# A graph layer with a mixture of experts: expert shares by DMA, a gate one group ahead, and node-pass matmuls moved forward

## The edit

The table product that spreads the shares is gone. The shares go as 8 rows of 512 to DRAM, and come back by two broadcast loads, together 1 MB, into a `share` buffer on all 128 partitions. Gate, shared chunk, top two and shares of group i+1 are worked in step i. In the node pass, flag transposes and biases of the next group are put ahead on TensorE, and VectorE's first `aggregate` of the next group is put after the last `combine`.

```diff
+        def spread_shares(i, s):
+            width = sum(group_tiles(z, i))
+            sp.wait_ge(comb_ready, i + 1)
+            sp.dma_start(shares[s, :, 0:width], comb_T[:, 0:width]).then_inc(share_saved, 16)
+            wait_unless_first(sp, product_ready, HC * i)
+            sp.wait_ge(share_saved, 16 * i + 16)
+            for e in range(2):
+                sp.dma_start(share[e * HALF:(e + 1) * HALF, :, 0:width],
+                             shares[s].rearrange("(c e) n -> e c n", e=2)[e, :, 0:width].partition_broadcast(HALF)
+                             ).then_inc(share_loaded, 16)
...
                 load_x(i + 2, (r + 2) % 4)
             if next_group(z, i, 3):
                 load_z(i + 3, (r + 1) % 2)
+            spread_shares(i, r % 2)
             if not isinstance(i, int) or i > 0:
                 store(i - 1, (r - 1) % 4)
...
             def weigh(c):
                 dve.wait_ge(relu_ready, HC * i + c + 1)
-                dve.wait_ge(weights_spread, HC * i + c + 1)
+                dve.wait_ge(share_loaded, 32 * i + 32)
                 wait_unless_first(dve, hid_low_ready, HC * i + c - 1)
                 nc.vector.tensor_tensor(product[:, c % 2, 0:width], relu_out[:, c, 0:width],
-                                        spread_bank[:, 0:width], ALU.mult).then_inc(product_ready, 1)
+                                        share[:, c, 0:width], ALU.mult).then_inc(product_ready, 1)
```

The node pass:

```diff
@@ TensorE
-                if i + 1 < NG and tile == 2:
+                if i + 1 < NG and tile == 1:
                     flag_transposes(i + 1)
-                if i + 1 < NG and tile == len(tiles) - 1:
-                    for ahead in range(len(tiles_of(i + 1))):
-                        bias(i + 1, ahead)
                 add_z(i, tile)
                 if on_pool(tile):
                     add_square(i, tile - 1)
+                if i + 1 < NG and tile == 1:
+                    for ahead in range(len(tiles_of(i + 1))):
+                        bias(i + 1, ahead)
@@ VectorE
                 if tile + 1 < len(tiles):
                     aggregate(i, tile + 1)
-                elif i + 1 < NG:
-                    aggregate(i + 1, 0)
                 combine(i, tile)
             split_low(i)
+            if i + 1 < NG:
+                aggregate(i + 1, 0)
```

More of the change, by code:

```diff
@@ L115, in gnn_moe_kernel @@
     zbuf = nc.dram_tensor("zbuf", [z.NG * z.GN, z.D], F32, kind="Internal").ap()
+    shares = nc.dram_tensor("shares", [2, z.NE, z.GN], F32, kind="Internal").ap()
     with ExitStack() as ctx:
@@ L134, in gnn_moe_kernel @@
         with ExitStack() as scope:
-            experts(nc, scope, z, t, bank, ident, bn2_rows, ring, ew, zbuf, out)
+            experts(nc, scope, z, t, bank, ident, bn2_rows, ring, ew, zbuf, shares, out)
 def scan_and_edges(nc, scope, z, t, bank, ident, node_affine, attn_rows, bn1, bias_rows, ring, gsum):
@@ L1085, in __init__ @@
         self.expert_no = sb("expert_no", [P, z.GT, z.NE])
-        self.pick_expert = sb("pick_expert", [P, z.HC, P], F32R)
 def combine_nodes(nc, scope, z, t, bank, ident, node_affine, attn_rows, bias_rows, bn2_rows, ring, ew, gsum, zbuf):
@@ L1108, in combine_nodes @@
     iota_i = sb("iota_i", [P, GT, NE], I32)
-    pick = [sb(f"pick{k}", [COMB, HC, P]) for k in range(2)]
-    no_weight = sb("no_weight", [P, HC * P])
     g2, b2 = sb("g2", [P, DC]), sb("b2", [P, DC])
@@ L1287, in _ @@
                                 base=-3 * NE, pattern=[[0, 1]], channel_multiplier=1).then_inc(tables, 1)
[L1288 to L1296, removed]
         nc.gpsimd.memset(square_sum[:], 0.0).then_inc(pool_summed, 1)
@@ L1357, in _ @@
                 layernorm(i, tile)
-                if tile == len(tiles) - 1 and i + 1 < NG:
-                    transposed_flags(i + 1)
                 if tile > 0:
@@ L1363, in _ @@
                     square(i - 1, len(tiles_of(i - 1)) - 1)
+                if tile == 1 and i + 1 < NG:
+                    transposed_flags(i + 1)
             split_high(i)
@@ L1422, in split_low @@
                 dve.wait_ge(e_loaded, 16 * LOADS)
-                dve.wait_ge(tables, 4)
+                dve.wait_ge(tables, 3)
                 nc.vector.tensor_scalar(w_out[:, SH, :], w_out[:, SH, :], w_out_scale[:, 0:1], None, ALU.mult
@@ L1439, in split_low @@
             if i == W_OUT + CH + 1:
-                nc.vector.tensor_scalar(ew.pick_expert[:].rearrange("p c m -> p (c m)"), no_weight[:], 0.0, None,
-                                        ALU.mult)
                 o.then(nc.vector.tensor_copy(ew.expert_no[:], iota_i[:]))
-                o.then(nc.vector.tensor_tensor(ew.pick_expert[0:COMB], pick[0][:], pick[1][:], ALU.add))
         nc.vector.memset(flags[:, :, :, 4:], 0.0)
@@ L1447, in _ @@
         nc.vector.memset(ones2[:], 1.0)
-        nc.vector.memset(no_weight[:], 0.0)
         nc.vector.memset(z_late[:, LATE - 1, z.LAST_T - 1, :], 0.0)
@@ L1560, in in_fours, with experts @@
         step(i, i % 4)
-def experts(nc, scope, z, t, bank, ident, bn2_rows, ring, ew, zbuf, out):
+def experts(nc, scope, z, t, bank, ident, bn2_rows, ring, ew, zbuf, shares, out):
     def sb(name, shape, dt=F32):
@@ L1573, in experts @@
     w_in_high, w_in_low, w_out_high, w_out_low = ew.w_in_high, ew.w_in_low, ew.w_out_high, ew.w_out_low
-    b_hidden, expert_no, pick_expert = ew.b_hidden, ew.expert_no, ew.pick_expert
+    b_hidden, expert_no = ew.b_hidden, ew.expert_no
+    EXACT = COMB
     assert NG % 4 == 0
@@ L1591, in experts @@
     y_high, y_low = sb("y_high", [P, 2, DC, GN], F32R), sb("y_low", [P, 2, DC, GN], F32R)
-    logits_T = sb("logits_T", [NE, GN])
+    of_expert = sb("of_expert", [EXACT + NE, GN])
+    logits_T, comb_T = of_expert[0:NE], of_expert[EXACT:EXACT + NE]
+    share = sb("share", [P, HC, GN])
     top, top_at = sb("top", [P, GT, 8]), sb("top_at", [P, GT, 8], U32)
@@ L1597, in experts @@
     chosen = [sb(f"chosen{k}", [P, GT, NE]) for k in range(2)]
-    comb = sb("comb", [P, GT, NE])
     comb_high = sb("comb_high", [P, GT, NE], F32R)
     comb_in = sb("comb_in", [P, GT, P])
+    comb = comb_in[:, :, EXACT:EXACT + NE]
     shared_relu = sb("shared_relu", [P, GN])
@@ L1617, in experts @@
               "comb_ready"))
-    hidden_done, relu_ready, weights_spread, product_ready, hid_high_ready, hid_low_ready = map(
-        sem, ("hidden_done", "hidden_relu_ready", "weights_spread", "product_ready",
-              "hid_high_ready", "hid_low_ready"))
+    share_saved, share_loaded = sem("share_saved"), sem("share_loaded")
+    hidden_done, relu_ready, product_ready, hid_high_ready, hid_low_ready = map(
+        sem, ("hidden_done", "hidden_relu_ready", "product_ready", "hid_high_ready", "hid_low_ready"))
     out_done, out_ready = sem("out_done"), sem("out_ready")
     t_bank, hid_bank, out_bank = bank[0:2], bank[2:4], bank[4:6]
-    gate_bank, spread_bank = bank[6], bank[7]
+    gate_bank = bank[6]
     logits_rows = gate_bank[:, 0:GT * NE].rearrange("p (t e) -> p t e", t=GT)
@@ L1708, in hidden_low @@
                                         hid_high[:, s, c, 0:width], ALU.subtract).then_inc(hid_low_ready, 1)
+            pool.wait_ge(comb_in_ready, i + 1)
             if next_group(z, i, 2):
@@ L1739, in high, with gate_and_shared, shared_parts, ratios @@
                                      ACT.Copy).then_inc(y_high_ready, 1)
+        def gate_and_shared(i, s):
+            width = sum(group_tiles(z, i))
+            act.wait_ge(gate_done, i + 1)
+            nc.scalar.activation(logits_T[:, 0:width], gate_bank[0:NE, 0:width], ACT.Identity,
+                                 bias=b_hidden[0:NE, SH:CH]).then_inc(logits_ready, 1)
+            wait_unless_first(act, shared_low, i)
+            nc.scalar.activation(shared_relu[HALF:P, 0:width], gate_bank[HALF:P, 0:width], ACT.Relu,
+                                 bias=b_hidden[HALF:P, SH:CH]).then_inc(shared_ready, 1)
+        def shared_parts(i, s):
+            width = sum(group_tiles(z, i))
+            wait_unless_first(act, out_done, count_of(i - 1, 0))
+            act.wait_ge(shared_ready, i + 1)
+            nc.scalar.activation(hid_low[HALF:P, s, SH, 0:width], shared_relu[HALF:P, 0:width], ACT.Copy)
+            nc.scalar.activation(hid_high[HALF:P, s, SH, 0:width], shared_relu[HALF:P, 0:width], ACT.Copy
+                                 ).then_inc(shared_high, 1)
+        def ratios(i):
+            nt = len(group_tiles(z, i))
+            act.wait_ge(gap_ready, i + 1)
+            nc.scalar.activation(ratio[:, 0:nt], gap[:, 0:nt], ACT.Exp).then_inc(ratio_ready, 1)
         layernorm(0, 0, range(GT))
@@ L1743, in _ @@
             high(0, 0, tile)
+        gate_and_shared(0, 0)
+        shared_parts(0, 0)
+        ratios(0)
         def step(i, r):
@@ L1759, in hidden_high @@
                                      ).then_inc(hid_high_ready, 1)
[L1761 to L1771, removed]
             relu(0)
@@ L1777, in step @@
                 high(i + 1, 1 - s, 1)
```

(121 more changed lines are left out.)

## The computation

```python
conv_out = jax.nn.relu(agg @ W_conv + b_conv)          # agg: mean of normalised rows over edges
z = _batchnorm(conv_out + h_attn + h, norm2_g, norm2_b)
x = x + z
y = _layernorm(x)
gate_logits = y @ Wg + bg                              # 8 experts
weights, selected = jax.lax.top_k(gate_logits, 2)
weights = softmax(weights)
comb = sum_k weights[k] * one_hot(selected[k], 8)      # a share per row and expert
h = relu(einsum('sd,edf->sef', y, W1) + b1)            # f = 64
out = einsum('se,sed->sd', comb, einsum('sef,efd->sed', h, W2) + b2)
shared = relu(y @ Ws1 + bs1) @ Ws2 + bs2
x = x + out + 0.5 * shared
```

## The kernel as it stood

| what | value |
|---|---|
| median of the timed runs | 1371.19 us |
| the profiled execution, its time | 1369.85 us |
| its span | 1367.8 us |
| TensorE (matmul) busy over the span | 1208.4 us, 88% |
| VectorE busy over the span | 905.5 us, 66% |
| TensorE busy, 860 to 1300 us (experts) | all 440 us, at granted clock 1.00 |
| loads and stores of the experts stage, issue to landing | out 4.3 us, x 5.3 us, z 7.6 us, 1 MB each |
| node pass, 620 to 640 us | DMA share 0.98, VectorE busy 14.45 of 20 us |
| node pass, 660 to 680 and 680 to 700 us | DMA share 0.71 and 0.84 |
| node pass, 560 to 700 us, VectorE waits for the bias matmul | 40.7 us in 14 waits |

### Profiler output for the unedited kernel

One profiled execution on the slowest core, in us unless ns is written; L12 is line 12 of the kernel. 1 busy time (PEld: TensorE's weight loads), 2 busy tenths in 40 slices (PEclk: granted clock), 3 DMA queues, 4 the chain that ended last, 5 costly groups with the idle time before them and its releaser, 6 DMA issues. The chain is left out here.

```text
span 1367.8 us, 16635 instructions
## 1 busy us (share of the span) xinstructions
PE 1208.4 (88%) x5315; PEld 832.0 (61%) x5315; DVE 905.5 (66%) x2393; ACT 650.7 (48%) x1050; POOL 635.1 (46%) x509
## 2 busy tenths in 40 slices
PE   5978799999899957677783799999999999999998
PEld 1312478777787821111112588888888888888886
DVE  7576677676677535667657777777766677777632
ACT  3364656565566505566551443444444444444441
POOL 5698457777677532233323343333344433333321
PEclk9999999999999978899995899999999999999999
DMA  9999488888787668999841222222233332222111
GB/s 347 368 331 319 134 216 156 142 147 145 144 157 138 87 139 252 340 333 330 288 148 62 92 90 96 93 93 93 93 113 106 130 113 92 92 92 86 53 57 47
DMA packets 116222, 217.24 MB, mean 159 GB/s; under 512 B 14649, under 2 KB 19797, under 8 KB 116144
## 3 DMA queue, kind: packets, MB, share of 16 engines
q1 hardware_dynamic: 98224, 173.72, 36.9%
q0 software_dynamic: 17920, 42.61, 17.4%
HBM read 133.69 MB, written 82.62 MB: 158 GB/s over the span
## 5 line engine op out<-in xcount | busy, mean ns | idle before, releaser
L1707 POOL TENSOR_TENSOR hid_low<-work,hid_high 128x512 fp32r<-128x512 f32 (+1 forms) x80 | 107.9, 1348 | 366.0 <-ACT hid_high L1758 366.0
L468 POOL DMA_INDIRECT gsum<-arena,scatter_at x80 | 130.5, 1632 | 85.4 <-issue 85.1
L2009 PE MATMUL bank<-y_high,w_in_high 128*128 128x512 f32 (+1 forms) x400 | 160.1, 400 | 1.4 <-DVE y_low L1858 1.4
L2050 PE MATMUL bank<-w_out_high,hid_high 128*128 128x512 f32 (+1 forms) x395 | 157.6, 399 | 0.7 <-issue 0.7
L2009 PE MATMUL bank<-y_low,w_in_high 128*128 128x512 f32 (+1 forms) x400 | 156.6, 392 | 0.0
L2009 PE MATMUL bank<-y_high,w_in_low 128*128 128x512 f32 (+1 forms) x400 | 156.6, 392 | 0.0
L1303 POOL TENSOR_TENSOR square_sum<-square_sum,z_square 128x512 f32<-128x512 f32 x39 | 59.8, 1534 | 147.6 <-ACT z_square L1335 147.6
L1008 PE MATMUL bank<-w_high,sum_high 128*128 128x512 f32 x320 | 125.8, 393 | 1.3 <-DVE w_low L826 1.3
L1008 PE MATMUL bank<-w_low,sum_high 128*128 128x512 f32 x320 | 125.9, 394 | 0.0
L1008 PE MATMUL bank<-w_high,sum_low 128*128 128x512 f32 x320 | 125.8, 393 | 0.0
L2050 PE MATMUL bank<-w_out_high,hid_low 128*128 128x512 f32 (+1 forms) x316 | 124.9, 395 | 0.0
(11 more groups left out here) (274 smaller groups left out, 2794.9 us busy)
## 6 DMA issues: line engine op xcount, KB each, us to landing
ring<-in_x SPq DMA_DIRECT2D x55, 1024.0 KB, 9.3
gsum<-zeros SPq DMA_DIRECT2D x20, 1056.0 KB, 13.6
sum_in<-gsum SPq DMA_DIRECT2D x19, 1056.0 KB, 7.8
out<-ring SPq DMA_DIRECT2D x19, 1024.0 KB, 4.3
ring<-zbuf SPq DMA_DIRECT2D x17, 1024.0 KB, 7.6
zbuf<-ring SPq DMA_DIRECT2D x15, 1024.0 KB, 5.4
dst_row<-in_dst SPq DMA_DIRECT2D x39, 128.0 KB, 4.2
zbuf<-z_late SPq DMA_DIRECT2D x2, 1024.0 KB, 11.7
```

The source lines that it names most:

```text
L468: nc.gpsimd.indirect_dma_start(gsum[:, :], bass.IndirectOffsetOnAxis(ap=scatter_at[:, j % 4, b:b + 1], axis=0), rows_out[:, j % 4, b, :], ...
L1707: nc.gpsimd.tensor_tensor(hid_low[:, s, c, 0:width], product[:, c % 2, 0:width], hid_high[:, s, c, 0:width], ALU.subtract).then_inc(hid_lo ...
L2009: last = nc.tensor.matmul(psum[:, 0:width], w[:, k, c * P:(c + 1) * P], m[:, s, k, 0:width], start=(k == 0 and m is y_high and w is w_in_h ...
L2050: last = nc.tensor.matmul(out_bank[tile % 2][0:n, :], m[:, s, k, at], w[:, k, :], start=(k == SH and m is hid_high), stop=(k == order[-1] ...
```

## A guess before measuring

The prediction took a loop through VectorE, store, loads, share write and broadcast, 32.0 us against TensorE's 29.6, to bound the experts stage. Sum: 1371 - 18 - 3 + 4 + 29 = 1383 us, range 1353 to 1400.

## Timing with the edit

New time over old: 1.0219, so slower.

The kernel went from 1370.76 us to 1400.60 us (median of four runs each): a ratio of 1.0219, 95% interval 1.0191 to 1.0246, so slower by some 30 us. The profiled execution of the changed kernel has a span of 1395.1 us, against 1367.8 before. Two large movements of opposite sign are in this: the experts stage begins 25 us sooner (TensorE's first transposes of it at 715.68 us, against 741.07), and takes some 52 us more.

A forecast was written before the change was run, and what follows sets the result against it.

The forecast's parts named there:

- TensorE would gain 0.93 us per step: Experts stage: four spreading products leave each TensorE step, 18 us over nearly 20 steps, if TensorE stays the bound at 29.6 us.
- TensorE would not stay the bound: Experts stage: a closed loop of 31.2 to 32.5 us holds the step, against 29.6 us for TensorE.
- 14.2 us for VectorE: Experts step, first product to last output add: 11.1 us less 1.2 for two low parts, plus 4.3 for top two and shares.
- 4.4 for the store: Experts step: the load of x waits 4.4 us for the store, issued only after the last output add.
- The 11.1 us in the first of them: VectorE in an experts step before the change: time from its first product to the last output add.
- The 8.3 to 9.3 us for the write behind the loads: Experts step: share write queued behind x and z, 8.3 us until z lands, up to 1 us for the write itself.
- the broadcast was put at 4.3 us: Experts step: the 1 MB broadcast, issued once the write has landed, was given the store's 4.3 us.
- 32.0 us: Experts stage: the loop's assumed length per step, from a range of 31.2 to 32.5 us, against 29.6.
- The 7 us of slack: Experts stage: of 36 us late over fifteen steps, some 7 are slack at TensorE and in the last steps.
- 4 were forecast: First experts step: no output work hides the new DMA trip, so about 4 us are lost.
- its DMA is full until 660 us: Node pass: DMA is full until 660 us, so the earlier biases bring only about 3 us after that.
- The way to the other side: Experts stage: write overtakes both loads, loop closes in 29.7 us, TensorE stays bound, kernel ends at 1355 us; faster given 0.35.

## Review

### Why the prediction was right in its direction and wrong in its size

The main cause of the slower kernel is the wait for the shares' trip through DRAM. VectorE's first product of a step waits for it, and the work behind that product has to be done before the next trip starts. With every DMA left in place, a constant row in the products in place of the shares, and that wait moved behind the third product, the kernel took 1322.0 us against 1400.6, with TensorE never idle in a middle step. The wait for the trip thus costs 78.6 us. In the changed kernel's trace one round is 14.2 us of VectorE, 4.35 for the store, 7.85 until the share write behind two loads has landed, and 7.75 for the broadcast. Together they are the step of 34.2 us. Before, TensorE's own work set it at 30.57.

- **TensorE would gain 0.93 us per step without the spreading products: right.** Without the wait the step is 29.5 us, against 30.55 in the kernel with the node-pass part alone; over 16 steps that is 17 us. Another 8 us came at the end, probably since the last steps have less left to do; I had not counted them.
- **TensorE would not stay the bound, as a round closes through VectorE, the store, two loads, the write and the broadcast: right.** Of its terms, 14.2 us for VectorE and 4.4 for the store came out. The 11.1 us in the first of them were not read as said: the last output add ended 10.5 us after the first product, and the rest is a product and a small operation that the change puts ahead of it. The 8.3 to 9.3 us for the write behind the loads were 7.85, as it landed about when z did and not behind it. The terms add up to 31.2 to 32.2 us, and not to 32.5.
- **The step that failed in the experts stage: the broadcast was put at 4.3 us, the time of a 1 MB store; it took 7.75 us from issue to first use.** With a quarter of its bytes it took 3.9, and the kernel 1343.5 us in one run. A round of 34.4 in place of 32.0 us over 15 steps is 36 us.
- **The 7 us of slack that were to soften this were not there.** Against the kernel without the wait, 3.5 us were lost in the first steps, where 4 were forecast, 74 us in the 15 middle steps, and only 1 us was recovered at the end. A second round, of nearly the same length, left no room: the next group's logits stand on ScalarE behind the copy of the second product, TensorE waits for them, and 18.4 us pass from the first product to the next shares. I hadn't followed it. It also goes with how little two reorderings helped: shares first in SyncE's list gave 1382.9 us, and shares on ScalarE's own queue 1378.1. In both the way from the first product to the next shares (17.2 and 18.4 us) stood in the step, and the rest of the step was the trip and, in the first, the load of x behind it.
- **The step that failed in the node pass: that its DMA is full until 660 us, "so the earlier biases bring only about 3 us after that".** The node-pass part alone brought 24.5 us (1348.3 against 1372.8). The DMA share of 0.98 stood beside only 329 GB/s; with the bias in time it was 1.04 at 393 GB/s. What set the pace was VectorE's wait of 2.74 us per group for the bias matmul, which stood in the table before as 40.7 us in 14 waits. With it gone a group took some 1.2 us less. With only TensorE's and ScalarE's order changed the kernel took 1347.0 us in one run, so the rest of that part does nothing that can be seen.

The two misses were of opposite sign: 21.5 us too little gained in the node pass, and some 37 us too little lost in the experts. The sum of 1383 us was 17 below the measured time, just outside the range. That it came so near, and on the right side, is luck. With the node pass at its measured 24.5 us and all else as it stood the sum would have been 1361.5 us, a faster kernel.

The way to the other side, in which the small write overtakes the two loads, did not come about: it landed 6.7 us after its issue, 2.5 us after x and about when z did.

On the queueing of the write, the Trainium skill, page "DMA: Bandwidth & Descriptors", section "Queues, rings and completion order", says that a DMA engine takes the descriptors of a ring in their order. By that rule the 16 KB write has its turn after both loads, and the traces agree: it took 6.7 us in the changed kernel, and 1.5 us with nothing ahead of it.

### What to carry to other kernels

Before an operation is moved from the bottleneck engine to a DMA trip, write down the whole round: from the first operation that waits for the trip, through everything that stands in order behind it on each engine and in the DMA issuer's list, to the start of the next trip. If that sum is longer than the bottleneck's work in a step, the move loses, however small the share of the DMA engines is (0.4 here). Follow every engine whose list passes the waiting operation, as there can be two such rounds, and cutting one shows only how near the other is. And a DMA busy share near 1 is no proof of a bound; look at the bytes per second beside it, and at a wait that comes back in every step.

### What the runs showed of the hardware

The broadcast of 8 rows of 2 KB onto 128 partitions, 1 MB written, ran slower than plain transfers of the same size. The DMA view of the changed kernel, 925 to 950 us in 40 slices:

```profile
DMA  0399990007799999997101899999950000000000
GB/s 0 125 380 400 374 377 23 0 23 167 252 393 370 387 334 311 370 429 282 59 13 36 131 308 180 275 226 216 203 105 13 0 0 0 0 0 0 0 0 0
```

First the store (up to 400 GB/s), then x and z (310 to 430), then the broadcast, mostly at 180 to 280 GB/s with the DMA engines just as busy. Beside the loads of x and z it took 10.9 us. In the chain of waits the broadcast took 7.0 us, and the store 4.3. Why a broadcast is slower was not tested.

After a stall TensorE's matmuls were slower for a while. The chain of waits of the changed kernel in one step, with the 14 matmuls of an output tile right behind the stall and those of a later one:

```profile
814.42 5.00 PE bank L2093 x14
...
826.31 3.19 PE bank L2093 x14
```

The mean granted clock was 0.95 in such steps, a mixture of the two levels. In the step from 925.10 to 959.27 us TensorE was idle for 3.02 us until 950.73 us; from 952 to 955 us the granted clock was 0.50, which is 1.2 GHz, and from 956 us 1.00, which is 2.4 GHz. In the steps in which TensorE was never idle (before, and without the wait for the trip) it was 1.00 throughout. The first output after the stall of the rows shown so cost 1.8 us more (5.00 against 3.19), and 1.6 to 3.0 us more at other places of the chain. This lies in the second round, and is part of the reason why it is as long as the first.
